# Linear attention of the second stage: products of rounded high and low parts, and the last turn moved into the next pair

**Profiler page.** The page is one execution under the profiler, slowest core; times in us unless marked ns, Lnnn a source line. Parts: engine busy times, 40 slices in busy tenths (PEclk is TensorE's granted clock), DMA queues, the critical chain, the costliest instruction groups (busy, mean ns, idle before and its releaser), DMA issues. The chain is left out here.

```text
span 1057.1 us, 16471 instructions
## 1 busy us (share of the span) xinstructions
PE 781.7 (74%) x5202; PEld 718.6 (68%) x5203; DVE 557.7 (53%) x1438; ACT 395.8 (37%) x1005; POOL 312.1 (30%) x417
## 2 busy tenths in 40 slices
PE   4768768988785368798698698796277669999900
PEld 2657767978774327798697698795266669999800
DVE  6447587786774443616625735534554544444423
ACT  4214666776776024113113114101244434444400
POOL 7103466474557134012112102000274000000075
PEclk9656988989898558767777687685588989999955
DMA  5682563545400400001000000001555411111163
GB/s 180 220 171 92 132 158 83 122 141 146 88 18 16 145 5 11 1 1 47 1 1 30 17 1 16 16 1 31 167 183 167 141 50 56 56 52 56 45 198 104
DMA packets 58443, 83.59 MB, mean 79 GB/s; under 512 B 10904, under 2 KB 48100, under 8 KB 58384
## 3 DMA queue, kind: packets, MB, share of 16 engines
q1 hardware_dynamic: 53632, 71.72, 24.5%
q0 software_dynamic: 4032, 10.23, 3.1%
q10 hardware_dynamic: 720, 0.89, 0.3%
HBM read 47.95 MB, written 34.67 MB: 78 GB/s over the span
## 5 line engine op out<-in xcount | busy, mean ns | idle before, releaser
L2400 POOL DMA_INDIRECT c_YK<-sc_expert_out,c_pos x32 | 33.3, 1041 | 206.9 <-PEq L2383 197.4
L1539 POOL TENSOR_TENSOR b_GLO<-b_G,b_GHI 128x256 fp32r<-128x256 f32 x48 | 35.0, 733 | 184.2 <-ACT b_GHI L1611 184.1
L475 POOL TENSOR_TENSOR a_PL<-a_PF,a_PH 98x240 fp32r<-98x240 f32 x96 | 59.4, 640 | 87.9 <-ACT a_PH L609 61.8
L179 PE MATMUL PS<-c_WG,c_XH 128*128 (+1 forms) x224 | 82.1, 367 | 4.3 <-DVE c_XS L2190 3.1
L2321 PE MATMUL PS<-c_WD,c_HH 128*128 (+1 forms) x336 | 68.4, 282 | 20.5 <-DVE c_HL L2195 20.5
L2321 PEld LDWEIGHTS PS<-c_WD,c_HH 128*128 128x128 f32 x336 | 58.1, 201 | 23.0 <-DVE c_HL L2195 22.2
L2202 DVE TENSOR_TENSOR c_H<-PS,c_SG 128x384 f32<-128x384 f32 x56 | 31.0, 555 | 80.9 <-PE PS L179 80.3
L734 DVE TENSOR_TENSOR a_PL<-a_PF,a_PH 98x784 fp32r<-98x784 f32 x48 | 54.9, 1143 | 9.9 <-ACT a_PH L609 9.7
L179 PE MATMUL PS<-c_WG,c_XS 128*128 (+1 forms) x224 | 59.5, 347 | 0.0
L1611 ACT ACTIVATE b_G<-PS,b_b 128x256 f32<-128x256 f32 x48 | 23.9, 498 | 88.6 <-PE PS L179 88.6
L2153 ACT ACTIVATE c_Y<-PS 128x192 f32<-128x192 f32 x56 | 18.5, 331 | 93.2 <-PE PS L2321 93.2
(11 more groups left out here) (348 smaller groups left out, 2562.8 us busy)
## 6 DMA issues: line engine op xcount, KB each, us to landing
c_rawg<-in_c_gu SPq DMA_DIRECT2D x9, 768.0 KB, 4.3
a_QA<-sc_rel SPq DMA_DIRECT2D x16, 336.0 KB
c_XT<-sc_sorted SPq DMA_DIRECT2D x56, 96.0 KB, 2.0
sc_expert_out<-c_Y SPq DMA_DIRECT2D x56, 96.0 KB, 1.6
a_QA<-sc_qk SPq DMA_DIRECT2D x16, 288.0 KB
a_KA<-sc_qk SPq DMA_DIRECT2D x16, 288.0 KB
sc_sorted<-z_zeros POOLq DMA_DIRECT2D x4, 960.0 KB, 9.6
sc_qk<-a_QKH SPq DMA_DIRECT2D x4, 768.0 KB, 3.8
```

Source lines behind the costliest of these rows:

```text
L179: ins = nc.tensor.matmul(out, a, b, start=(n == 0), stop=(n == len(terms) - 1 and not more))
L475: ins = pool.tensor_tensor(PL[0:rows, s % 2, cols], PF[0:rows, s % 2, cols], PH[0:rows, s % 2, cols].bitcast(F32), ALU.subtract)
L1539: pool.tensor_tensor(GLO[:, m, tokens(u)], G[:, k % 4, :], GHI[:, m, tokens(u)].bitcast(F32), ALU.subtract)\
L2400: pool.indirect_dma_start(YK[k][:, t, :], None, YSd, bass.IndirectOffsetOnAxis(ap=pos[:, t, k:k + 1], axis=0))\
```

**Timings so far.**

| what | value |
|---|---|
| profiled execution: time, span | 1058.88 us, 1057.1 us |
| granted TensorE clock, mean of the span | 0.794 |
| TensorE busy, whole span | 781.7 us (74%) |
| VectorE, ScalarE, GpSimd busy | 557.7, 395.8, 312.1 us |
| 490 to 570 us (one pair of the second stage): TensorE busy, clock | 69.35 us, 0.74 |
| the same: VectorE, ScalarE, GpSimd busy | 40.13, 18.06, 11.89 us |
| key-value sums L1850, 400 to 722 us | 192 instructions, 25.5 us |
| numerators L1858, 400 to 722 us | 192 instructions, 41.7 us |

**Task.**

```python
x = x + (gelu(h @ mlp_w1.T + mlp_b1) @ mlp_w2.T + mlp_b2)       # end of the first block
t = tokens(x)
qkv = layernorm(t) @ qkv_w.T + qkv_b
q_p = relu(ratio * einsum('blhd,md->blhm', q, proj_mat)) + EPS
k_p = relu(ratio * einsum('blhd,md->blhm', k, proj_mat)) + EPS
kv    = einsum('blhm,blhd->bhmd', k_p, v)       # key-value sums
k_sum = k_p.sum(axis=1)
num   = einsum('blhm,bhmd->blhd', q_p, kv)      # numerators
den   = einsum('blhm,bhm->blh', q_p, k_sum)
t = t + (num / den[..., None]) @ proj_w.T + proj_b
logits = layernorm(t) @ W_router + expert_bias  # used by the third stage
```

**Modification.** It does two things in the second stage. The operands of the key-value sums and the numerators are kept as rounded high parts and low parts, and each product becomes three (high by high, low by high, high by low); VectorE, ScalarE and GpSimd write the parts, and YB gives way to adding in place. And the turn of ZU with the router product goes from between the two second products of the MLP to the next pair: ZU is turned behind Z's first turn, and the router product stands between queries and keys. The hidden products of the next pair, `hidden(it + 1, 0, p)`, stand at other places between key-value sums and numerators.

```diff
-        QP = sb("QP", [P, MT, PAIR])
-        KPR = sb("KPR", [P, NT, NH * FM])
-        VM = sb("VM", [P, NT, NH, HD + 1])
-        KV = sb("KV", [P, 2, MT, 2, HD + 1])
+        QH, QL, KH, KL, VH, VL, KVH, KVL = ...        # all F32R, same shapes
+        kfull = [raw1[:, n // 2, (n % 2) * 384:(n % 2 + 1) * 384] for n in range(4)]
+        qfull = [raw2[:, 3 * n:3 * n + 3, :].rearrange("p a b -> p (a b)")[:, 0:2 * TOK] for n in range(2)]
 # gpsimd, step
-                        y_ok.wait(pool, it, u + 1)
-                        pool.tensor_tensor(YB[:, tiles(u), :], Y[:, tiles(u), :], bc(rows[:, 1, :], 1, 2), ALU.add).then_inc(yb_ok.sem, 1)
+                        z_ok.wait(pool, it, 2 * u + 2)
+                        pool.tensor_tensor(Y[:, tiles(u), :], Y[:, tiles(u), :], bc(rows[:, 1, :], 1, 2), ALU.add).then_inc(yb_ok.sem, 1)
+                    for n in range(2 * NT):
+                        j, c = divmod(n, 2)
+                        k_hi.wait(pool, it, n + 1)
+                        pool.tensor_tensor(KL[:, j, c * 384:(c + 1) * 384], kfull[n % 4], KH[:, j, c * 384:(c + 1) * 384].bitcast(F32),
+                                           ALU.subtract).then_inc(k_lo.sem, 1)
 # scalar
+                def queries_high(it):
+                    for k in range(MT):
+                        u, m = divmod(2 * k, MT)
+                        q_ok.wait(act, it, k + 1)
+                        act.activation(QH[:, m:m + 2, tokens(u)], qfull[k % 2].rearrange("p (a b) -> p a b", a=2), ACT.Copy)\
+                            .then_inc(q_hi.sem, 1)
+                def keys_high(it, tiles_u):
+                    for j in tiles_u:
+                        for c in range(2):
+                            k_rd.wait(act, it, 3 * j + c + 1)
+                            act.activation(KH[:, j, c * 384:(c + 1) * 384], kfull[(2 * j + c) % 4], ACT.Copy).then_inc(k_hi.sem, 1)
+                        k_ps.wait(act, it, 3 * j + 3)
+                        act.activation(VH[:, j, :, 0:HD], PS[:, kbank(3 * j + 2), 0:C].rearrange("p (h d) -> p h d", d=HD), ACT.Copy)\
+                            .then_inc(v_hi.sem, 1)
 ...
+                    apply(it, 1, 0)
+                    high_parts(it, 1, 0)
+                    if it:
+                        for u in range(2):
+                            high_parts(it - 1, 3, u)
+                    apply(it, 1, 1)
+                    high_parts(it, 1, 1)
 # vector
+                def query_low(it, k):
+                    u, m = divmod(2 * k, MT)
+                    q_hi.wait(dve, it, k + 1)
+                    dve.tensor_tensor(QL[:, m:m + 2, tokens(u)], qfull[k % 2].rearrange("p (a b) -> p a b", a=2),
+                                      QH[:, m:m + 2, tokens(u)].bitcast(F32), ALU.subtract).then_inc(q_lo.sem, 1)
 ...
                         low_parts(it, 1, u)
+                        if u == 0 and it:
+                            for k in range(2):
+                                low_parts(it - 1, 3, k)
 # tensor
 def key_values(it, u, j):
-                        ins = mm(..., KPR[:, 2 * u + j, m * P:(m + 1) * P], VM[...], ...)
+                        for n, (k, v) in enumerate(((KH, VH), (KL, VH), (KH, VL))):
+                            ins = mm(PS[:, 2 + u, 2 * m * (HD + 1):2 * (m + 1) * (HD + 1)], k[:, t, cols],
+                                     v[:, t, 2 * m:2 * m + 2, :].rearrange("p a d -> p (a d)"), ...)
 def numerators(it, u, j):
-                                 QP[:, m, ...], KV[:, u, m, :, :].rearrange("p a d -> p (a d)"), start=True, stop=True)
+                        for n, (q, kv) in enumerate(((QH, KVH), (QL, KVH), (QH, KVL))):
+                            ins = mm(heads_place(2 * u + j)[...], q[:, m, rows_t],
+                                     kv[:, u, m, :, :].rearrange("p a d -> p (a d)"), start=(n == 0), stop=(n == 2))
 def step(it):
-                    for u in range(2):
-                        transposes(it, 1, u)
-                        split(it, 1, u)
-                        queries(it, u)
+                    transposes(it, 1, 0)
+                    if it:
+                        for u in range(2):
+                            transposes(it - 1, 3, u)
+                    split(it, 1, 0)
+                    queries(it, 0)
+                    transposes(it, 1, 1)
+                    if it:
+                        split(it - 1, 3, 0)
+                    split(it, 1, 1)
+                    queries(it, 1)
+                    if it:
+                        logits(it - 1)
                     keys(it, 0)
 ...
+                    if more:
+                        k_rd.wait(pe, it, 12)
+                        for u in range(2):
+                            split(it + 1, 0, u)
+                        hidden(it + 1, 0, 0)
                     k_rd.wait(pe, it, 6)
+                    k_lo.wait(pe, it, 4)
+                    key_values(it, 0, 0)
+                    if more:
+                        hidden(it + 1, 0, 1)
+                    key_values(it, 0, 1)
 ...
                     if more:
                         for p in range(MT):
                             hidden(it + 1, 1, p)
-                        second(it + 1, 0)
-                    for u in range(2):
-                        transposes(it, 3, u)
-                    ... (router product)
-                    if more:
-                        second(it + 1, 1)
+                        for u in range(2):
+                            second(it + 1, u)
```

More of the change, by code:

```diff
@@ L1378, in layer1_attention @@
         GLO = sb("GLO", [P, MT, PAIR], F32R)
-        QP = sb("QP", [P, MT, PAIR])
-        KPR = sb("KPR", [P, NT, NH * FM])
-        VM = sb("VM", [P, NT, NH, HD + 1])
-        KV = sb("KV", [P, 2, MT, 2, HD + 1])
+        QH = sb("QH", [P, MT, PAIR], F32R)
+        QL = sb("QL", [P, MT, PAIR], F32R)
+        KH = sb("KH", [P, NT, NH * FM], F32R)
+        KL = sb("KL", [P, NT, NH * FM], F32R)
+        VH = sb("VH", [P, NT, NH, HD + 1], F32R)
+        VL = sb("VL", [P, NT, NH, HD + 1], F32R)
+        KVH = sb("KVH", [P, 2, MT, 2, HD + 1], F32R)
+        KVL = sb("KVL", [P, 2, MT, 2, HD + 1], F32R)
         rden = sb("rden", [P, NT, NH])
@@ L1407, in layer1_attention @@
         mu_ok = sig("moments_u_ok", 2)
-        t_ps = sig("t_ps", 6)
-        x_hi = sig("x_hi", 12)
-        x_lo = sig("x_lo", 12)
+        t_ps = sig("t_ps", 4)
+        x_hi = sig("x_hi", 8)
+        x_lo = sig("x_lo", 8)
+        t3_ps = sig("t3_ps", 2)
+        x3_hi = sig("x3_hi", 4)
+        x3_lo = sig("x3_lo", 4)
         m1_ps = sig("m1_ps", MT)
@@ L1421, in layer1_attention @@
         k_rd = sig("k_rd", 3 * NT)
+        q_hi = sig("q_hi", MT)
+        q_lo = sig("q_lo", MT)
+        k_hi = sig("k_hi", 2 * NT)
+        k_lo = sig("k_lo", 2 * NT)
+        v_hi = sig("v_hi", NT)
         kv_ps = sig("kv_ps", 2)
@@ L1507, in step, with store_logits @@
                         .then_inc(z_out.sem, 16)
+                def store_logits(it):
                     lg_ok.wait(sp, it, 1)
@@ L1519, in _ @@
                     step(it)
+                store_logits(NIT - 1)
                 u_out.wait(sp, NIT, 0)
@@ L1525, in _ @@
             def _(pool):
-                pchain(pool, pool.memset(KV[:, :, :, :, :], 0.0))
-                pool.memset(VM[:, :, :, HD:], 1.0)
+                for w in (KVH, KVL):
+                    pool.memset(w[:, :, :, :, :].bitcast(F32), 0.0)
+                pool.memset(VL[:, :, :, HD:].bitcast(F32), 0.0)
+                pchain(pool, pool.memset(VH[:, :, :, HD:].bitcast(F32), 1.0))
                 pool.wait_ge(loaded, 16 * NLOAD)
@@ L1597, in high_parts @@
                         t0_ps.wait(act, it, u + 1)
+                    elif n == 3:
+                        t3_ps.wait(act, it, u + 1)
                     else:
                         t_ps.wait(act, it, 2 * (n - 1) + u + 1)
-                    (h, _, x), done = (xin, x_hi) if n else (xin0, x0_hi)
+                    (h, _, x), done = ((xin0, x0_hi), (xin, x_hi), (xin, x_hi), (xin0, x3_hi))[n]
                     for dst, src in zip((h[:, tokens(u)], x[0:C2, tokens(u)]), turned(n, u)):
@@ L1632, in step @@
                         apply(it, 3, u)
-                    for u in range(2):
-                        high_parts(it, 3, u)
+                    if not more:
+                        for u in range(2):
+                            high_parts(it, 3, u)
                 apply(0, 0, 0)
@@ L1645, in low_parts @@
                 def low_parts(it, n, u):
-                    (h, l, x), high_ok, done = (xin, x_hi, x_lo) if n else (xin0, x0_hi, x0_lo)
+                    (h, l, x), high_ok, done = ((xin0, x0_hi, x0_lo), (xin, x_hi, x_lo), (xin, x_hi, x_lo), (xin0, x3_hi, x3_lo))[n]
                     high, split = turned(n, u)
-                    high_ok.wait(dve, it, 4 * max(n - 1, 0) + 2 * u + 2)
+                    high_ok.wait(dve, it, (0, 0, 4, 0)[n] + 2 * u + 2)
```

(129 more changed lines are left out.)

14 lines of the change are left out of this document (8 added, 6 removed).

**Effect.** The kernel now needs 3.9% more time.

The change makes the kernel slower: 1101.12 us median (1096.8 to 1103.07) against 1061.28 us for the kernel before on the same chip, a ratio of 1.039 with a 95% interval of 1.0354 to 1.0427. The profiled execution has a span of 1099.6 us, against 1057.1 us.

The account below looks back on a forecast made before the run. The prediction took TensorE to bound the second stage: +32 us of added instructions, -12 us of idle time, +4 us of longer waits, +24 us in all, a few back for the clock; 1079 us, range 1061 to 1096 us.

Parts of the forecast that it names:

- new waits: Second stage: waits for Z (8.3 us) and VectorE's query reads (9.3 us) grow by some 4 us in all.
- a better clock: Second stage: a slightly less starved clock after new waits gives a few us back.
- the count of TensorE instructions: Key-value and numerator products: three rounded instructions replace two fp32 ones at equal cost each, 192 instructions more.
- The failed step, first half: Key-value sums and numerators: 192 added instructions cost 21 us at 0.11 us, 40 at 0.21; taken as 32 us.
- The failed step, second half: Second stage: moving ZU's turn and the router product cuts waits for ZU and low parts, about 12 us back.
- VectorE's delay of Z: Second stage: ZU's low parts go ahead of Y's second normalization on VectorE, so the 8.3 us wait grows.
- The strongest way to the other side: Second stage: reordering removes 37 us of waits, added instructions cost only 21 us, giving 1043 us; faster by over 1%: 0.08.
- The key path: Keys in the second stage: added ScalarE and GpSimd steps should be covered by interleaved hidden products, except in the last pair.

**Why the prediction had the direction right and the size wrong.**

The prediction was 1079 us, slower, in a range of 1061 to 1096 us; the kernel took 1101.12 us. It had three terms: 192 more TensorE instructions for +32 us, waits given back by moving the last turn (the transpose of the normalized result ZU, with the router product) into the next pair for -12 us, and new waits for +4 us, in all +24 us, less a few for a better clock. The chip gave +42 us in the second stage (324.1 to 366.1 us), and nothing elsewhere. The clock got no better: 0.71 over the stage against 0.74.

**The main cause is the count of TensorE instructions, and it was seen.** An fp32 key-value sum or numerator ran as two instructions, the change makes it three, and a narrow rounded instruction takes as long as an fp32 one. With the third product left out, and every added pass of the other engines, every new wait and the moved turn kept, the kernel took 1058.27 us, the time of before (ratio 1.0029, 0.9991 to 1.0067), and its stage was 40.9 us shorter than the changed kernel's. With one rounded product in place of each fp32 one, the kernel before fell to 1007.37 us. The Trainium skill ("TensorE: Matmul & The Clock Gate", section "LDWEIGHTS (loading the stationary operand)") has the time of a load follow its columns; an estimate from its formula is 128 / 1.2 = 107 ns here. By that rule the trace agrees at the full clock, where loads of 128 columns start 0.11 us apart with 8, 34 or 204 columns streamed. At the half clock they start 0.21 us apart, and there the measurement decides. The Trainium skill ("FP8 and Floating Point Precision", section "TensorE Precision Notes") describes a true fp32 product as four passes; read as four times the cost of a rounded one, that would have made three for one a gain. In this trace the whole fp32 product of 34 columns is two instructions and takes 0.23 us at the full clock, twice a rounded one, and the measurement decides.

**The failed step, first half: the price of one added instruction.** The prediction took 0.11 us at the full and 0.21 us at the half clock, assumed "the numerators mostly at the half clock", and settled on 32 us, 0.17 us each. The added instructions cost 0.213 us each on the mean, 40.9 us in all. For the numerators the price was right: their line grew by 20.0 us (41.7 to 61.7), 0.21 us for each of 96. It failed for the key-value sums, where the 32 us leave about 12: their line grew by 25.1 us (25.5 to 50.7), 20.4 of it by the third product alone (30.3 us without it) and 4.7 with the rest of the change. Their price had been read from where the old products stood: the first 36 key-value instructions of a pair ran at the full clock (4.12 us). The prediction did not ask what clock a longer run of such products would be granted, to the old ones as well as to the added ones. In the changed kernel TensorE stands at 1.2 GHz for 44 us of the second pair (552 to 596 us, clock 0.50), in the kernel before for 22 us (540 to 562 us, clock 0.53), and most key-value sums now run there too. That the narrow products themselves bring this price was shown by giving all 576 instructions of the two lines 204 columns in place of 34: the stage's clock rose from 0.71 to 0.86, the distance between their starts fell from 0.21 to 0.11 us, and the kernel's time from 1101.12 to 1044.77 us.

**The failed step, second half: idle time given back.** The prediction took 12 us from the waits for low parts and ZU and returned 4 us, a net of 8 us. The waits did fall by 18.3 us, more than it said, but 15.1 us came back as a longer wait for Z (+5.0 us), a new gap after Z's second turn (5.1 us), waits for V's low parts (4.3 us) and for the keys' buffers (1.4 us), less 0.7 us at the query reads. What remains is 3.2 us. With the third product left out, and so at the count of instructions of before, TensorE's busy time was 4.0 us above that of before (276.79 against 272.75 us, clock 0.73 against 0.74), so that the move and all added passes together cost 1.1 us of the stage in place of giving 8 back. With the move alone the kernel took 1054.31 us, ratio 0.9976 (0.9935 to 1.0017): the wait for Z grew from 8.3 to 21.6 us. The prediction had VectorE's delay of Z on its list, but put the filler that left the place ahead of Z's turn, ZU's turn and the router product between the two second products, at nothing: with the move alone Z's first turn waited 2.3 to 3.8 us in each of three pairs, where it had not waited before. The two misses are of a size: 9 us for the price and 9 us for the idle time make up the 18 us between +24 and +42. Both are differences between single profiles, uncertain by a few microseconds; the medians say the same (1101.12 us with the third product, 1058.27 without it, 1061.28 before).

**The strongest way to the other side**, 1043 us with 37 us of waits removed and 21 us of instructions, was wrong in both its numbers: 3 us and 41 us.

**The key path** (the added ScalarE and GpSimd steps on the keys) was expected to be covered by the hidden products except in the last pair. TensorE never waited for the keys' low parts. It came out the other way round for V's: three waits, 4.3 us in all, one in each pair that has hidden products, ahead of the first of them, and none in the last pair.

**What to carry to other kernels.**

Before replacing an fp32 product by rounded ones, count the instructions that each takes in the trace and how far apart they start: here instructions with a 128-column load started 0.11 us apart at the full clock with 8, 34 or 204 columns, so three rounded ones in place of two fp32 ones cost half as much again. Price an added TensorE instruction at the granted clock of the stretch in which it will stand, and ask whether more of its kind lengthen the stretch at the half clock; here the price read from the old key-value sums was too low for that reason. A product that is moved away from in front of a wait was itself a filler: look at what is left there while the other engine works.

**What the runs showed of the hardware that was not expected.**

- The granted clock fell to 1.2 GHz with TensorE busy without a gap: in the kernel before it was busy for all of 520 to 540 us (clock 0.93 over this stretch, 1.00 from 524 us on), and the clock then stood at 0.53 from 540 to 562 us, among products of 34 columns and hidden products. The Trainium skill ("TensorE: Matmul & The Clock Gate", section "What's actually happening") ties the two levels to idle and busy; by that rule alone the stretch should have kept the full clock, and the measurement decides.
- The same key-value and numerator instructions with six times the columns made the changed kernel 56 us faster (1101.12 to 1044.77 us). 204 columns started 0.11 us apart where 34 had started 0.21 us apart.
- Leaving out 192 narrow instructions from the kernel before (one rounded product in place of each fp32 one) saved 54.1 us of the stage, 0.28 us each, more than their own pace at the half clock; the stage's clock rose from 0.74 to 0.82.
